# A graph network on one core: the record's terms moved from GpSimd to VectorE, the segment sums ahead of the edge net's matmul, and the destination passes with four buffers

## The chip, the cores and the metric

One core of a Trainium2 chip runs the whole program. The engines are TensorE (PE in the profile, its weight loads PEld), VectorE (DVE), ScalarE (ACT), GpSimd (POOL) and SyncE (SP), each with its own queue of instructions; they wait for each other by semaphores. The metric is the device time of one execution in microseconds, less is better. TensorE's clock is granted at one of two levels, 1.2 or 2.4 GHz; the profile shows the mean share.

## What is computed

A network of four graph layers over 12,500 nodes with 16 features and 412,500 edges. The parts that matter here:

```python
# layer 0, per edge; summed over the source node
msg = edge_vals[:, None] * xi * xj / (D + E_ * xi + H * xj)       # D 5.0, E_ 0.9, H 0.1
f = f + segment_sum(msg, edge_src, n)
# layer 1, twice: a message per edge, by its type, summed over the destination
agg = segment_sum(msg * norm[:, None], dst, n)
# layer 2: an edge net, then twice a message per edge, summed over the destination
w = relu(edgefeats @ fnet_w1 + fnet_b1) @ fnet_w2 + fnet_b2
m = einsum('ei,eio->eo', xj, w.reshape(-1, 16, 16)); agg = segment_sum(m, edge_dst, n)
# layer 3: the sources' features summed over the destination
agg = zeros_like(features).at[dst].add(x[src])
```

So there are five sums over the destination: two convolutions, two rounds of the edge net's messages and the last sum.

## The kernel before

The edges are first counted and sorted into records of 35 values, in rows of four edges each, by source block and destination block (up to 5.8 ms into the span; the change does not touch this). Then come:

**The first pass over the records** (from 5.8 to 8.5 ms). The 960 groups of 128 rows are taken in 240 units of four groups, in pairs with two sets of buffers. Per unit: SyncE loads the records (`unit_load`, L489). ScalarE casts the key that says which source row an edge wants (L763), copies the edge attributes, the norm, the type and the destination keys (L768 to L771) and the four node blocks (L775). VectorE compares the keys with a row of column numbers, which gives the one-hot matrices S0 (`unit_hots`, L1736). TensorE turns them (L1120), ScalarE copies the turned ones out (L781) and SyncE stores them in DRAM for all later passes; TensorE turns the attributes (L1124), gathers the source rows by matmul (L1133) and multiplies the attributes with the edge net's first weights (L1139); ScalarE applies the relu (L789) and SyncE stores the hidden rows. GpSimd (`unit_pair`, L631) works out where the record's key row goes (L639), the neighbour's features times the edge weight (L641), a running offset (L642), the place as an integer, twice (L643, L644) and 0.1 of the neighbour's features plus 5 (L645), and then scatters the key rows (L582). VectorE takes the gathered rows (`unit_body`, L1752): it adds their three parts (L1757), forms the divisor and the product (L1762, L1763), divides (L1766, L1767) and splits the message into three bf16 parts (L1770 to L1773). TensorE sums the messages by source with the one-hots (`unit_sum`, L1141), and VectorE takes these sums (`unit_keep`, L1744). The order of the work is written out by hand: every engine has its own loop over pairs of units (`loop_pairs`, L70), and `hold` (L353) is a wait on a semaphore. On TensorE a unit is turned, gathered and sent through the edge net (`unit_turn`, L1113), and the segment sum of the unit before comes last.

**Five passes over the edges.** Each has a source part, in which the sources' rows are gathered and turned into messages of three bf16 parts, scattered to DRAM in the order of the destinations, and a destination part, in which the 120 chunks of eight groups are summed. Each destination part (`dest_pass`, L534 on SyncE, L1262 on TensorE, L1884 on VectorE; `dest_keys`, L929 on ScalarE): SyncE loads a chunk's messages into one of two buffers MS, and in the first pass its key rows into KC; ScalarE casts the keys (first pass only, L937) and doubles them (L941); VectorE makes one-hots of them in two halves D (L1903); TensorE sums the messages with them, 16 matmuls per half (L1279); VectorE reduces the three parts of the sums out of PSUM into GR (`keep`, L1891). A load waits until its buffer's chunk of two before has been summed, TensorE's first half until VectorE has taken the sums of two chunks before. After a destination part, VectorE runs scans over GR, and the next layer follows.

Here is how VectorE's loop of a destination part sets its order:

```python
v.tensor_tensor(D[s]..., pair_cols(COL1B, 16, P), pair_keys(KD[h]..., 16, P), ALU.is_equal).then_inc(dst_hot, 1)
if s == 0 and not start:
    keep(k - 1, 1 - h)
```

## Time and profile before

| | |
|---|---|
| median of 3 runs | 20,117.51 us (20,080.78 to 20,123.74) |
| the profiled execution | 20,081.38 us, span 20,079.6 us |
| mean granted share of TensorE's clock | 0.723 |
| TensorE busy (matmul) | 10,832.0 us, 54% |
| VectorE busy | 14,912.6 us, 74% |
| ScalarE busy | 4,484.6 us, 22% |
| GpSimd busy | 10,330.4 us, 51% |
| transfers | 1802.64 MB, 90 GB/s on average |

The profile is of one execution. A busy share is an average over very different stages: the first pass and the destination parts are read by themselves, from the busy time of their stretch and from the order of time inside it. A row of the order of time gives the start in us, how long it lasted, the engine, the line, the operation with what it writes and reads, how many were merged, and in brackets the idle time before it and what ended that.

### The profile page before, as it was taken

The numbers are of one execution on the slowest core, as the hardware profiler recorded it, in microseconds if no ns is written. First come the engines' busy times: TensorE is split into PE (matmuls) and PEld (weight loads), VectorE is DVE, ScalarE is ACT, GpSimd is POOL, SyncE is SP. The second block draws the span as 40 slices with busy tenths as digits, with TensorE's granted clock in tenths as the row PEclk, the third lists the DMA queues.
The fourth block names the chain that finished last, engine by engine and source line by source line (L and its number), as shares of the span: only waits on it lengthen the run. The fifth ranks groups of instructions, "written<-read, shape, count | busy, mean of one in ns | idle before, by whom it ended". The sixth has DMA issues, their size and how long they took to land.

```text
span 20079.6 us, 448007 instructions
## 1 busy us (share of the span) xinstructions
PE 10832.0 (54%) x126768; PEld 7596.1 (38%) x126768; DVE 14912.6 (74%) x22546; ACT 4484.6 (22%) x15807; POOL 10330.4 (51%) x11351
## 2 busy tenths in 40 slices
PE   1634454444546666645644655577774777763224
PEld 1533344444434444445533555333333333332113
DVE  3846676776756666689967988899998899995007
ACT  0000000000014444433312332133331333322331
POOL 0026777777765555547721774155550455532771
PEclk9867888878765555578856887688885788875555
DMA  8001111111113332323342333322223222233344
GB/s 328 18 14 30 32 30 33 30 32 30 30 54 95 95 95 95 95 79 118 118 95 72 118 117 117 94 106 102 106 106 100 92 104 103 105 107 101 141 141 109
DMA packets 1540031, 1802.64 MB, mean 90 GB/s; under 512 B 1066442, under 2 KB 1250554, under 8 KB 1462394
## 3 DMA queue, kind: packets, MB, share of 16 engines
q1 hardware_dynamic: 1218394, 1339.64, 21.2%
q0 software_dynamic: 293936, 297.88, 4.7%
q10 hardware_dynamic: 27120, 157.58, 1.9%
q8 instruction: 339, 5.55, 0.1%
q14 instruction: 242, 1.98, 0.0%
HBM read 1135.91 MB, written 658.41 MB: 89 GB/s over the span
## 4 chain that ended last, share of the span: by engine, by line
issue 29%; POOL 28%; DVE 18%; PE 13%; DMA 4%; ACTq 3%; ACT 2%; DVEq 2%; SPq 0%; POOLq 0%
POOL rec_rows L582 13%; POOL msg_rows L582 12%; PE psW L1238 4%; ACTq L751 3%; DVE NORM L1876 3%; DVE hots L1903 3%; PE psW L1124 2%; PE psW L1139 2%; DMA hots<-msg_rows 2%; PE psM L1279 2%; DVE TA L1869 2%; DVE AR L1740 1%; POOL parts L667 1%; PE psM L1231 1%; PE psT L1120 1%
## 5 line engine op out<-in xcount | busy, mean ns | idle before, releaser
L582 POOL DMA_INDIRECT msg_rows<-parts,DPX x4800 | 4661.8, 971 | 2291.9 <-issue 1393.8
L582 POOL DMA_INDIRECT rec_rows<-big,PUT x3224 | 3183.7, 987 | 1046.8 <-issue 978.6
L1238 PE MATMUL psW<-FW,hids 64*128 64x512 f32 x7680 | 2656.8, 770 | 719.0 <-DVE NORM L1876 600.8
L1903 DVE TENSOR_TENSOR hots<-COL1B,KD 128x2048 bf16<-128x2048 bf16 x1200 | 1429.7, 1219 | 1519.5 <-ACT KD L941 1435.3
L1869 DVE TENSOR_REDUCE TA<-NORM 128x64 f32<-128x1088 f32 x1440 | 1836.0, 1275 | 0.0
L1876 DVE TENSOR_TENSOR NORM<-psW,AR 128x1024 f32<-128x1024 f32 x1440 | 1736.2, 1214 | 54.0 <-PE psW L1238 32.4
L1212 PE MATMUL psW<-TA,hots 128*128 128x128 bf16 x11520 | 976.5, 253 | 1107.7 <-ACT TA L818 1036.7
L582 POOL DMA_INDIRECT key_rows<-keys,DPX x960 | 957.0, 997 | 1184.4 <-ACT keys L771 945.0
L1279 PE MATMUL psM<-hots 128*128 128x48 bf16 x19200 | 957.3, 213 | 1105.9 <-DVE big L1891 504.9
L667 POOL TENSOR_TENSOR parts<-TB,parts 128x512 bf16<-128x512 f32 x480 | 559.2, 1165 | 1926.2 <-ACT parts L829 1921.3
L1848 DVE TENSOR_TENSOR hids<-psW,TB 128x512 f32<-128x512 f32 x1920 | 1302.9, 682 | 259.8 <-PE psW L1212 225.2
L1212 PEld LDWEIGHTS psW<-TA,hots 128*128 128x128 bf16 x11520 | 864.4, 115 | 1177.0 <-issue 1176.9
L1279 PEld LDWEIGHTS psM<-hots 128*128 128x128 bf16 x19200 | 834.7, 116 | 1230.7 <-issue 1227.5
L1840 DVE TENSOR_REDUCE TA<-hids 128x64 f32<-128x512 f32 x1920 | 1275.9, 675 | 0.0
L743 ACT CAST big<-ETYP 128x52 f32<-128x52 int32 x62 | 17.7, 286 | 5577.9 <-DMA rec_rows<-big,PUT 4024.7
L1072 PE MATMUL psH<-big,ID 128*128 128x294 f16 (+3 forms) x5638 | 760.2, 279 | 886.1 <-DVE hids L1683 886.1
L818 ACT COPY TA<-big 128x384 bf16 (+2 forms) x2400 | 824.3, 359 | 1668.2 <-issue 1628.2
L1059 PE MATMUL psT<-IDENTB,DHB 128*98 128x128 bf16 x3224 | 365.2, 243 | 1504.8 <-DVEq L1660 1439.4
L1238 PEld LDWEIGHTS psW<-FW,hids 64*128 64x128 f32 x7680 | 718.2, 220 | 822.3 <-issue 786.8
L660 POOL TENSOR_TENSOR TB<-TA,parts 128x512 f32<-128x512 f32 x240 | 276.9, 1154 | 1395.6 <-ACT parts L823 1395.1
L869 ACT COPY AR<-psM 128x64 f32<-128x64 f32 x1920 | 408.0, 212 | 2395.3 <-PE psM L1231 1929.7
L1212 PE MATMUL psW<-TB,hots 128*128 128x128 bf16 x11520 | 896.2, 246 | 68.5 <-ACT TB L818 64.8
(400 smaller groups left out, 25643.6 us busy)
## 6 DMA issues: line engine op xcount, KB each, us to landing
hots<-hot_rows SPq DMA_DIRECT2D x600, 1024.0 KB
hots<-msg_rows SPq DMA_DIRECT2D x600, 384.0 KB, 3.2
hot_rows<-hots SPq DMA_DIRECT2D x240, 512.0 KB, 4.1
hids<-hid_rows SPq DMA_DIRECT2D x240, 512.0 KB
msg_rows<-parts,DPX POOLq DMA_INDIRECT x4800
rec_rows<-TB ACTq DMA_DIRECT2D x4, 16800.0 KB, 102.4
TB<-rec_rows SPq DMA_DIRECT2D x240, 280.0 KB, 3.1
hid_rows<-hids SPq DMA_DIRECT2D x240, 256.0 KB, 2.1
```

The lines of the kernel that those rows point to most:

```text
L582: return nc.gpsimd.indirect_dma_start(out=rows[:, :], out_offset=bass.IndirectOffsetOnAxis(ap=idx, axis=0), in_=slot[:, c * w:(c + 1) * w] ...
L667: nc.gpsimd.tensor_tensor(mp[:, :, 2, :], RES.rearrange("p (c f) -> p c f", f=F), mp[:, :, 1, :], ALU.subtract).then_inc(rows_made, 1)
L818: nc.scalar.copy(RH[g % 4][:, 0:w], table[:, bass.ds(block * w, w)]).then_inc(rows_ready, 1)
L1072: return mm(region(a, n), w, over(v, n, NB), stop=False, skip_group_check=True, **kw)
L1212: last = mm(bank[:, q * P:(q + 1) * P], ST[h][:, c:c + P], RH[g % 4][:, part * P:(part + 1) * P], start=(part == 0), stop=(part == 2))
L1238: last = mm(psW[g % 2][:, b * 512:(b + 1) * 512], HT2[h][rows, g * P:(g + 1) * P], FW2[rows, :], start=True, stop=True)
L1279: last = mm(psM[:, h * 512 + (s * UG + g) * W3:h * 512 + (s * UG + g + 1) * W3], D[s][:, c:c + P], MS[h][:, m:m + W3], start=(q == 0), sto ...
L1840: v.tensor_reduce(M16[h][:, g * Q * F:(g + 1) * Q * F].rearrange("p (q o) -> p q o", q=Q), TMP[g % 4].rearrange("p (q o r) -> p q o r", q= ...
L1848: v.tensor_tensor(TMP[g % 4].rearrange("p (q o r) -> p q o r", q=Q, r=R), bank.rearrange("p (q o r) -> p q o r", q=Q, r=R), tn[:, g * Q:(g ...
L1869: v.tensor_reduce(M16[h][:, g * Q * F:(g + 1) * Q * F].rearrange("p (q o) -> p q o", q=Q), PROD[g % 4], AX.X, ALU.add).then_inc(m_reduced, 1)
L1876: v.tensor_tensor(PROD[g % 4][:, :, :, 0:F], psW[g % 2][:, :].rearrange("p (q o i) -> p q o i", q=Q, o=F), xs, ALU.mult).then_inc(w_read, 1)
L1903: v.tensor_tensor(D[s].rearrange("p (c k t) -> p c k t", c=16, t=2), pair_cols(COL1B, 16, P), pair_keys(KD[h][:, s * 16:(s + 1) * 16, :], ...
```

## The change

It does three things. (1) In the first pass GpSimd's six tensor instructions go. VectorE works out the places (and the running offset) at the start of a unit, casts the keys itself in place of ScalarE, forms 0.1 of the neighbour's features plus 5 behind the reductions, and multiplies the product of the features with the edge weight behind the reciprocal, in two steps; GpSimd keeps the scatters. (2) On TensorE the matmul of the edge net's first layer (`unit_hidden`) comes behind the segment sum of the unit before; its relu moves on ScalarE into the next unit, between the row copies and the copies of the turned one-hots; on SyncE the next record load comes ahead of the store of the hidden rows and waits for VectorE's product with the weight. (3) In the destination parts the messages have four buffers, two of them in `parts` (the keys too), and a load waits for the chunk four before; ScalarE copies the sums out of PSUM (KEPT) and GpSimd adds the three parts (PARTSUM, then GR); VectorE's reduction goes.

```diff
+        KEPT = [TA[:, h * 384:(h + 1) * 384] for h in range(2)]
+        PARTSUM = [TA[:, 768 + h * GC * F:768 + (h + 1) * GC * F].rearrange("p (g f) -> p g f", g=GC) for h in range(2)]
-        MS = [hots[:, 2048 + h * 768:2048 + (h + 1) * 768].bitcast(BF16) for h in range(2)]
+        MS = [t[:, o + h * 768:o + (h + 1) * 768].bitcast(BF16) for t, o in ((hots, 2048), (parts, 0)) for h in range(2)]
...
@@ SyncE, first pass @@
+                    if not last:
+                        hold(sp, "sp", unit_rows, u + 1)
+                        hold(sp, "sp", unit_copied, u + 1)
+                        unit_load(t + 1, s)
                     hold(sp, "sp", hid_relu, u + 1)
                     sp.dma_start(hid_rows[bass.ds(t, 1), :, s * 512:(s + 1) * 512].rearrange("a p x -> p (a x)"),
                                  HTU[s]).then_inc(hid_put[s], 16)
-                    if not last:
-                        hold(sp, "sp", unit_terms, u + 1)
-                        hold(sp, "sp", unit_hot, u + 1)
-                        hold(sp, "sp", unit_copied, u + 1)
-                        unit_load(t + 1, s)
...
@@ SyncE, destination part @@
-                        if not first:
-                            hold(sp, "sp", dst_summed, 2 * k - 2 + n * 2 * NCH)
+                        if not first:
+                            hold(sp, "sp", dst_summed, 2 * k - 6 + n * 2 * NCH)
...
@@ GpSimd, first pass @@
-                    pst.do(nc.gpsimd.tensor_tensor(WHERE[s], rec[:, :, 0, F + 5], moving, ALU.add))
-                    pst.did(nc.gpsimd.tensor_tensor(four(XJW[s]), rec[:, :, :, 0:F], rec[:, :, :, F + 2].unsqueeze(3).to_broadcast([P, UG, Q, F]), ALU.mult))
...
+                    hold(pool, "pool", unit_copied, t * 2 + s + 1)
+                    hold(pool, "pool", places_ready, t * 2 + s + 1)
                     for g in range(UG):
                         scatter(key_rows, SUB, KR[s], g, DPX[s][:, g:g + 1]).then_inc(key_put[s], 16)
...
@@ GpSimd, destination part (new) @@
+                        hold(pool, "pool", sums_moved, k + (1 + n * NCH))
+                        nc.gpsimd.tensor_tensor(PARTSUM[h], kept[:, :, 0, :], kept[:, :, 1, :], ALU.add).then_inc(parts_added, 1)
+                        hold(pool, "pool", parts_added, k + (1 + n * NCH))
+                        nc.gpsimd.tensor_tensor(GR[:, bass.ds(k * GC, GC), :], PARTSUM[h], kept[:, :, 2, :], ALU.add).then_inc(sums_kept, 1)
...
@@ ScalarE, destination part (new) @@
+            def keep(n, k, h, first):
+
+                hold(act, "act", dst_summed, k * 2 + (2 + n * 2 * NCH))
+                if not first:
+                    hold(act, "act", sums_kept, k + (n * NCH - 1))
+                nc.scalar.copy(KEPT[h], psM[:, h * 512:h * 512 + GC * W3]).then_inc(sums_moved, 1)
...
                         nc.scalar.copy(KD[h][:, :, :], doubled(DKB[:, sl], GC * Q)).then_inc(keys_doubled, 1)
+                        if not (first and b == 0):
+                            keep(n, k - 1, 1 - h, first and n == 0 and b < 3)
...
@@ TensorE, first pass, pair of units @@
                 unit_turn(u + 1, 1, first, False)
                 unit_sum(u, 0, first)
+                unit_hidden(u + 1, False)
...
@@ VectorE, first pass @@
+                st.do(v.tensor_copy(SKB.rearrange("p (g q) t -> p g q t", g=UG), REC2[s][:, :, :, F + 3].unsqueeze(3).to_broadcast([P, UG, Q, 2])))
...
+                st.do(v.tensor_tensor(DPX[s][:, 0:UG], rec[:, :, 0, F + 5], GOFF[:, s * UG:(s + 1) * UG], ALU.add))
+                st.did(v.tensor_copy(DPOS[:, bass.ds(u * UG, UG)], DPX[s][:, 0:UG]))
+                st.did(v.tensor_scalar(GOFF[:, s * UG:(s + 1) * UG], GOFF[:, s * UG:(s + 1) * UG], float(GC * P), None, ALU.add))
+                st.settle()
+                dve.sem_inc(places_ready, 1)
...
+                st.did(v.tensor_scalar(four(DN), xj, 0.1, 5.0, ALU.mult, ALU.add))
                 st.settle()
                 dve.sem_inc(unit_read, 1)
-                hold(dve, "dve", unit_terms, u + 1)
-                st.did(v.scalar_tensor_tensor(out=DN, in0=XI, scalar=0.9, in1=DNA[s], op0=ALU.mult, op1=ALU.add))
-                st.did(v.tensor_tensor(MM, XI, XJW[s], ALU.mult))
+                st.did(v.scalar_tensor_tensor(out=DN, in0=XI, scalar=0.9, in1=DN, op0=ALU.mult, op1=ALU.add))
+                st.did(v.tensor_tensor(four(MM), four(XI), xj, ALU.mult))
+                st.settle()
+                st.did(v.reciprocal(DN, DN))
+                st.did(v.tensor_tensor(four(MM), four(MM), rec[:, :, :, F + 2].unsqueeze(3).to_broadcast([P, UG, Q, F]), ALU.mult))
                 st.settle()
                 dve.sem_inc(unit_rows, 1)
-                st.do(v.reciprocal(DN, DN))
...
@@ VectorE, destination part @@
-                            if s == 0 and not start:
-                                keep(k - 1, 1 - h)
```

In program order, VectorE's part of a unit in the first pass, from the one-hots (AR) to the division (TA holds the gathered rows, the divisor and the product; TB the record; keys the cast key, and before also GpSimd's terms). Before:

```order
L1740 TENSOR_TENSOR AR<-COL1B,keys 128x2048
L1757 TENSOR_REDUCE TA<-psM 128x128 x2
L1762 SCALAR_TENSOR_TENSOR TA<-TA,keys 128x256
L1763 TENSOR_TENSOR TA<-TA,keys 128x256
L1766 RECIPROCAL TA<-TA 128x256
L1767 TENSOR_TENSOR TA<-TA 128x256
```

And now:

```order
L1776 TENSOR_TENSOR DPX<-TB,GOFF 128x4
L1777 COPY DPOS<-DPX 128x4
L1778 TENSOR_SCALAR GOFF<-GOFF 128x4
L1759 CAST keys<-TB 128x32
L1760 TENSOR_TENSOR AR<-COL1B,keys 128x2048
L1785 TENSOR_REDUCE TA<-psM 128x128 x2
L1789 TENSOR_SCALAR TA<-TB 128x256
L1792 SCALAR_TENSOR_TENSOR TA<-TA 128x256
L1793 TENSOR_TENSOR TA<-TA,TB 128x256
L1795 RECIPROCAL TA<-TA 128x256
L1796 TENSOR_TENSOR TA<-TA,TB 128x256
L1799 TENSOR_TENSOR TA<-TA 128x256
```

Four instructions stand ahead of the one-hots, one behind the reductions and one behind the reciprocal.

TensorE's end of a unit in the first pass (the attributes turned, the two halves of the gather, the edge net's matmul on keys and FW, the segment sum on parts and AR). Before:

```order
L1124 MATMUL psW<-IDENT,keys 52x128 x4
L355 REGISTER_ALU
L1133 MATMUL psM<-TA,hots 128x48 x8
L1133 MATMUL psM<-TB,hots 128x48 x8
L1139 MATMUL psW<-keys,FW 128x512
L1148 MATMUL psW<-parts,AR 128x49 x16
```

And now:

```order
L1136 MATMUL psW<-IDENT,keys 52x128 x4
L1145 MATMUL psM<-TA,hots 128x48 x8
L1145 MATMUL psM<-TB,hots 128x48 x8
L1162 MATMUL psW<-parts,AR 128x49 x16
L1153 MATMUL psW<-keys,FW 128x512
```

The sum of the unit before stands ahead of the edge net's matmul.

GpSimd's end of the second convolution's source part and what follows (parts and DPX are the messages' parts and their places). Before:

```order
L667 TENSOR_TENSOR parts<-TB,parts 128x32x16
L582 DMA msg_rows<-parts,DPX 245760x192 x8
L76 REGISTER_ALU
L76 COMPARE_AND_BRANCH
L660 TENSOR_TENSOR TB<-TA,parts 128x512
```

And now:

```order
L652 TENSOR_TENSOR parts<-TB,parts 128x32x16
L584 DMA msg_rows<-parts,DPX 245760x192 x8
L78 REGISTER_ALU
L78 COMPARE_AND_BRANCH
L675 TENSOR_TENSOR TA<-TA 128x128
L677 TENSOR_TENSOR big<-TA 128x128
```

Between the two source parts GpSimd now has the destination part's two adds per chunk.

## Rows read from the trace of the kernel before

**Rows 1.** Busy time by stage: length, PE, PEld, DVE, ACT, POOL, clock, DMA share, GB/s.
```profile
5812.00:8534.00 2722.00, 1673.45 (x13888) 1108.21 (x13888) 1771.13 (x3108) 1148.49 (x3597) 1457.57 (x2399) 0.57 0.31 95
10203.00:10735.00 532.00, 190.80 (x3824) 165.84 (x3824) 339.10 (x359) 54.91 (x238) 0.00 (x0) 0.50 0.47 91
12388.00:12733.00 345.00, 190.67 (x3827) 165.81 (x3825) 336.82 (x357) 28.61 (x117) 0.00 (x0) 0.50 0.52 135
```

**Rows 2.** Groups in the first pass: count | busy us, mean ns | idle before, releasers.
```profile
L1740 DVE TENSOR_TENSOR AR<-COL1B,keys 128x2048 bf16<-128x2048 bf16 x240 | 294.7, 1228 | 657.6 <-ACT keys L763 657.6
...
L789 ACT ACTIVATE hids<-psW,FB 128x512 f32<-128x512 f32 x239 | 164.3, 687 | 529.6 <-PE psW L1139 529.6
```

**Rows 3.** Order of time, VectorE, one unit of the first pass.
```profile
7016.47 1.23 DVE L1740 TENSOR_TENSOR AR<-COL1B,keys 128x2048 bf16<-128x2048 bf16 x1 [4.33 <-ACT keys L763]
7017.95 1.02 DVE L1757 TENSOR_REDUCE TA<-psM 128x128 f32<-128x384 f32 x2 [0.26 <-DVE AR L1740]
...
7020.14 1.75 DVE L1766 RECIPROCAL TA<-TA 128x256 f32<-128x256 f32 x1
...
7022.79 0.42 DVE L1771 TENSOR_TENSOR TA<-TA,parts 128x256 f32<-128x256 f32 x1
...
7024.97 0.15 DVE L1748 COPY big<-psW 128x4 f32 x1
7025.95 1.23 DVE L1740 TENSOR_TENSOR AR<-COL1B,keys 128x2048 bf16<-128x2048 bf16 x1 [0.82 <-ACT keys L763]
```

**Rows 4.** Order of time, VectorE, destination part of the second pass.
```profile
12600.79 0.56 DVE L1891 TENSOR_REDUCE big<-psM 128x384 f32 x1
...
12603.68 0.56 DVE L1891 TENSOR_REDUCE big<-psM 128x384 f32 x1
12604.15 2.35 DVE L1903 TENSOR_TENSOR hots<-COL1B,KD 128x2048 bf16<-128x2048 bf16 x2
```

**Rows 5.** Order of time, VectorE and ScalarE, destination part of the first pass.
```profile
10443.17 0.24 ACT L941 COPY KD<-keys 128x64 bf16 x1 [0.28 <-ACT keys L937]
10443.76 1.23 DVE L1903 TENSOR_TENSOR hots<-COL1B,KD 128x2048 bf16<-128x2048 bf16 x1 [3.43 <-ACT KD L941]
...
10451.53 0.22 ACT L937 CAST keys<-hots 128x32 f32 x1 [5.36 <-DMA hots<-key_rows]
10452.61 1.23 DVE L1903 TENSOR_TENSOR hots<-COL1B,KD 128x2048 bf16<-128x2048 bf16 x1 [3.14 <-ACT KD L941]
```

**Rows 6.** A scaled and shifted tile on VectorE: count, ns least/median/most, times, form.
```profile
L1380 DVE TENSOR_SCALAR TA<-H x1: 977/977/977, 28.9 to 28.9; 128x1568 f32<-128x1568 f32 x1
```

**Rows 7.** The second cast of the message's parts on VectorE, all units.
```profile
L1772 DVE CAST parts<-TA x240: 295/619/623, 5829.0 to 8539.5; 128x256 bf16<-128x256 f32 x120
```

**Rows 8.** Order of time, GpSimd and VectorE, first unit; GpSimd beside rows 3.
```profile
5811.52 0.20 POOL L639 TENSOR_TENSOR keys<-TB,GOFF 128x4 f32<-128x4 f32 x1 [11.77 <-DMA TB<-rec_rows]
5811.80 0.64 POOL L641 TENSOR_TENSOR keys<-TB 128x256 f32<-128x256 f32 x1
5811.84 1.68 DVE L1740 TENSOR_TENSOR AR<-COL1B,keys 128x2048 bf16<-128x2048 bf16 x1 [3.53 <-ACT keys L763]
5812.54 1.07 POOL L642 TENSOR_SCALAR GOFF<-GOFF 128x4 f32<-128x4 f32 x1
...
7022.97 0.75 POOL L641 TENSOR_TENSOR parts<-TB 128x256 f32<-128x256 f32 x1
```

**Rows 9.** Order of time, TensorE, one unit of the first pass.
```profile
7005.09 0.58 PE L1120 MATMUL psT<-IDENTB,AR 128*128 128x128 bf16 x4 [2.10 <-DVE AR L1740]
...
7010.64 2.04 PE L1139 MATMUL psW<-keys,FW 52*128 52x512 f32 x2 [0.32 <-ACT keys L785]
```

**Rows 10.** The record loads of the first pass (L490).
```profile
DMA to landing us min/median/max: 2.8/3.1/3.9
```

**Rows 11.** ScalarE's copy out of PSUM in the last source part.
```profile
L901 ACT CAST parts<-psM x480: 479/479/482, 18415.0 to 19626.5; 128x384 bf16<-128x384 f32 x160
```

**Rows 12.** Order of time, TensorE, destination part of the second pass.
```profile
12602.63 0.80 PE L1279 MATMUL psM<-hots 128*128 128x48 bf16 x16 [0.32 <-DVE hots L1903]
```

More of the change, by code:

```diff
@@ L43 @@
 CPAIRS = NCH // 2
+DEEP = 4
+QUADS = NCH // DEEP
 NSUB = NG * P
@@ L551, in dest_pass @@
                         sp.wait_ge(key_put[h], 16 * UG * NCH)
-                loop_pairs(sp, pair, end=CPAIRS)
+                loop_pairs(sp, quad, end=QUADS)
             for n, name in enumerate(NAMES):
@@ L754, in _, with relu @@
             XPF = XP.rearrange("p j a k -> p (j a k)")
+            def relu(u, s, stores):
+                hold(act, "act", hid_done, u + 1)
+                if not isinstance(stores, int) or stores > 1:
+                    hold(act, "act", hid_put[s], stores * 16 - 16)
+                nc.scalar.activation(HTU[s], psW[1][:, 512:1024], ACT.Relu, bias=FB1[:, 0:1]).then_inc(hid_relu, 1)
             def unit_pair(t, first):
@@ L760, in unit_pair @@
                     hold(act, "act", unit_in[s], t * 16 + 16)
-                    if not first:
-                        hold(act, "act", unit_hot, u - 1)
-                    nc.scalar.copy(SKB[s].rearrange("p (g q) t -> p g q t", g=UG), REC2[s][:, :, :, F + 3].unsqueeze(3).to_broadcast([P, UG, Q, 2]))\
-                        .then_inc(unit_keys, 1)
                     if not first:
@@ L776, in unit_pair @@
                     last.then_inc(rows_ready, 1)
+                    if not (first and s == 0):
+                        relu(u - 1, 1 - s, t + s)
                     if not first:
@@ L800, in _ @@
             act.wait_ge(tables_made, 1)
-            loop_pairs(act, unit_pair, end=NCH)
+            unit_pair(0, True)
+            unit_pair(1, False)
+            with act.Fori(2, NCH) as t:
+                unit_pair(t, False)
+            relu(2 * NCH - 1, 1, NCH)
             act.wait_ge(scans_done, 1)
@@ L1161, in unit_pair @@
                 unit_sum(u + 1, 1, first)
+                if not last:
+                    unit_hidden(u + 2, False)
             unit_turn(0, 0, True, True)
+            unit_hidden(0, True)
             loop_pairs(pe, unit_pair, end=NCH - 1)
@@ L1263, in dest_pass, with quad @@
                 per = 32 if n == 0 else 16
-                base = 0 if n == 0 else 32 * CPAIRS + (n - 1) * 16 * CPAIRS
-                def pair(t, first):
-                    for h in range(2):
-                        k = t * 2 + (h + n * NCH)
+                base = 0 if n == 0 else 32 * QUADS + (n - 1) * 16 * QUADS
+                def quad(t, first):
+                    for b in range(DEEP):
+                        h = b % 2
+                        k = t * DEEP + (b + n * NCH)
                         for s in range(2):
@@ L1271, in pair @@
                             if s == 0:
-                                hold(pe, "pe", ms_in[h], t * per + (per + base))
-                                if not (first and n == 0):
-                                    hold(pe, "pe", sums_kept, k - 1)
+                                hold(pe, "pe", ms_in[b], t * per + (per + base))
+                                if not (first and n == 0 and b < 2):
+                                    hold(pe, "pe", sums_moved, k - 1)
                             for g in range(UG):
```

92 lines of the change are left out of this document (39 added, 53 removed).

## The prediction

> **What bounds the kernel now.** I read the busy shares by stage first, then the waits and the order of time on VectorE inside the two stages that the change touches. The table by stage [rows 1] shows the first pass over the records at 2722 us for its 240 units, 11.34 us each, the first destination pass at 532 us for 120 chunks, 4.43 each, and a later destination pass at 345 us (there are four such). Everything else of the 20,080 us is outside the diff, so I leave it as it is.
>
> In the first pass no engine is full: per unit TensorE is busy 6.97 us, ScalarE 4.79, VectorE 7.38, GpSimd 6.07 [rows 1]. What ends VectorE's waits is ScalarE's cast of the selection keys at L763: 657.6 us before the 240 one-hots of L1740 [rows 2]. That cast is late because ScalarE handles one unit after the other, and at the end of each it waits for the edge net's matmul, 529.6 us in all, to apply its relu at L789 [rows 2]; at each pair of units it also reads block numbers. Where VectorE does not wait for ScalarE, its unit takes 9.48 us from one-hot to one-hot (7016.47 to 7025.95) [rows 3]; 0.82 of that lies before the second one-hot, with the loop's branch in it, which every other unit lacks, so I take 9.28 as the mean. The remaining 2.06 us of the 11.34 is the wait.
>
> In a later destination pass VectorE never rests: one-hot, the reduction that takes the sums out of PSUM, one-hot, and again, 2.89 us from reduction to reduction [rows 4]. Two one-hots in a row take 2.35, and as each is 1.22 long the second starts 1.13 after the first: neighbours on VectorE overlap by about 0.08. In the first destination pass VectorE instead waits 3.1 to 3.4 us per two chunks for the keys, because ScalarE waits 5.36 us for the key rows to land [rows 5]; two chunks take 8.85 us there (10443.76 to 10452.61). Two buffers let the loads start only when a chunk has been summed.
>
> **First pass, VectorE.** Added per unit: the three instructions for the places, four elements wide. The copy L1748 of that width lasts 0.15 [rows 3]; three make 0.46, and with a wait for the last key scatter, a wait between the first two and a signal I add 0.26, which is what stands between L1740 and L1757 for two waits: 0.72. The cast of the keys, 32 elements, 0.15 to 0.20, and a wait: 0.22. The scaled neighbour term, 256 elements: between 0.15 for 4 elements [rows 3] and 0.98 for 1568 [rows 6] a line gives 0.29, less 0.08 of overlap 0.21; were it as slow as a two-input instruction (0.42, L1771) it would be 0.34. The product with the edge weight: 0.42 less 0.08, 0.34. A wait for GpSimd's terms goes: 0.11, half of the 0.26. Sum 1.38.
>
> Removed: GpSimd's tensor work. L1772's cast takes 0.62 in the median and 0.295 at its shortest [rows 7]; the cast follows L1771, which ends at 7023.21 [rows 3], and GpSimd's 256-element product runs at just that time, from 7022.97 to 7023.72 [rows 8]. Nothing but scatters is left on GpSimd, so 0.32 comes back. Net 1.06, and VectorE's unit is 10.34 us.
>
> Does anything else hold it? On TensorE one unit runs from the first transposition at 7005.09 to the end of the edge net's matmul at 7012.68 [rows 9], 7.6 us with the waits on ScalarE's copies; the segment sum, 16 matmuls like a destination half's, adds 0.80 [rows 12] and the relu, now between the row copies and the first copies of the turned one-hots, 0.69 [rows 2]: 9.1, under 10.34. The edge net's matmul moves behind the sum and so behind a wait for VectorE's message, but VectorE asks for the next gather only a whole unit later. ScalarE's block reads lie in that slack. SyncE's record load is moved ahead of the store of the hidden rows, and waits for the end of the weight product instead of GpSimd's terms: the cast 0.26, 3.67 from the one-hot to the reciprocal (7016.47 to 7020.14 [rows 3]) and 0.10 for the scaled term less the dropped wait, 1.75, the product 0.34, a signal 0.10: 6.2 us after the key cast starts, plus 0.15 to issue and 3.1 to land [rows 10], 9.5 in all, 0.8 short of the unit. GpSimd has four scatters of about 1 us left. So 1.00 us per unit, 240 us in all.
>
> **Destination passes.** VectorE loses the reduction, 0.47 per chunk of its line, which would leave 2.26. ScalarE takes the sums out of PSUM (0.48, from the copy of the same shape at L901 [rows 11]), and GpSimd adds the three parts with two instructions of 128 elements. Such an instruction alone is 0.20 for 4 elements and 0.64 for 256 [rows 8], so 0.42 for 128. It is not free of VectorE. The one-hot of the first pass, the same form as those here, took 1.68 us at 5811.84 and not 1.23, 0.45 more: GpSimd's product of 0.64 had started 0.04 before it. And GpSimd's 4-element instruction behind it took 1.07 and not 0.23, ending 0.09 after the one-hot [rows 8]. Each waits for the other. With VectorE full of one-hots, each add will first wait for one to end and then hold the next. The price: a 4-element GpSimd instruction that has waited ends 0.09 after the VectorE instruction, a 256-element one 0.51 after (7023.72 against the end of L1771 at 7023.21) [rows 3, 8], so 0.30 for 128; and the held one-hot ended 1.08 after GpSimd's product (5813.52 against 5812.44). From one-hot end to one-hot end that is 1.38 and not 1.13, and a chunk is 2.76. Bounds: nothing held, 2.33 (ScalarE's line, below), and each add holding its whole 0.42, 3.10. I take 2.76, which comes from rows of the same instructions. Gain 0.13 over 480 chunks: 62 us.
>
> The Trainium skill states in "SBUF — State Buffer", section "Who interferes with whom", that a VectorE instruction with two SBUF inputs and a GpSimd instruction that reads SBUF exclude each other for the whole instruction. By that the chunk would be 3.10 and the later passes slower than now; the row of 1.68 agrees that the one waits for the other, but the one-hot lost less than the whole of the product.
>
> In the first destination pass four buffers start a load three chunks ahead. SyncE's two issues per chunk and a landing even 1 us later than the 3.1 of the records then fit into four chunks, and the transfers' share of 0.47 at 4.43 us [rows 1] is 2.1 us of work per chunk. What remains is ScalarE's line: behind the sum (0.80 on TensorE and about 0.2 around it [rows 12]) come the copy out of PSUM 0.48, the cast 0.22, a wait of 0.28, the doubling 0.24 and 0.35 until the one-hot starts (10443.41 to 10443.76) [rows 5], with two more waits 2.87; two one-hots follow, 2.76: 5.63 for two chunks, 2.82. I take 2.85. Gain 1.58 over 120 chunks: 190 us. In the later passes the cast and its wait are missing, 2.3 and 2.35 for two chunks, 2.33 each: no bound when the adds hold the one-hots. At the end of each pass the last copy and adds cost about 1.2 us more, 6 in all.
>
> **Sum.** 240 + 190 + 62 - 6 = 486 us. Against the profiled execution's 20,081 us that is 19,595; the median of the runs shown stands 36 us higher, so I say 19,630.
>
> **Rivals.** (a) *The adds slip past.* VectorE's neighbours overlap, so GpSimd might get its turns in the small waits for the sums. Chunks of 2.33, and 2.6 in the first pass: 240 + 269 + 220 - 6 = 723 us, 19,395. The two held instructions speak against it. (b) *The whole instruction is held*, 3.10 and 3.15: 240 + 154 - 101 - 6 = 287 us, 19,830. For it, the adds read with a stride; against it, the 0.45 out of 0.64. (c) *The first pass gains nothing*, since its pace may be set by TensorE and ScalarE as a ring and not by the key cast: 190 + 62 - 6 = 246 us, 19,870. Against it, the 9.1. Together with (b) 47 us would be left, 20,070. (d) *Slower.* The record load is now asked for only after the weight product, and the next key cast waits for it. From 3.9 us to landing the load sets the unit; the trace has 2.8 to 3.9 [rows 10]. From 6.0 us a unit is 12.4 and the whole change is lost; at 6.5, with the stores of the turned one-hots and the hidden rows in the same queue, 12.9, which makes 20,081 + 374 - 246, about 20,245 with the 36.
>
> **How the numbers follow.** Forecast 0.51 (by itself 19,540 to 19,720: the unit 0.25 us off, or the adds' hold 0.05 off per add), (a) 0.17, (b) 0.16, (c) 0.08, (b) with (c) 0.03, (d) 0.05. The range from 19,400 to 19,870 takes in the forecast, (b) and about half of (a) and of (c); some 0.2 is outside. A measurement here tells 0.2%, 40 us, from no change. Faster by more: 0.51 + 0.17 + 0.16 + 0.08 = 0.92; (b) with (c) lies at that border and counts as the same, 0.03; slower 0.05.
>
> **What would show it.** In the first pass: no wait for a key cast of ScalarE before the one-hots, the cast L1772 (now L1804) at 0.30 throughout, 10.3 us per unit whatever clock TensorE is granted. In a later destination pass: one-hots of about 1.4 in place of 1.22, GpSimd's adds of up to 1.5, chunks near 2.76, no wait for landing in the first. One-hots of 1.22 throughout would mean (a), of 1.6 (b); 11 us per unit with VectorE waiting for TensorE (c), for the record load (d). A time above 19,880 would make the forecast wrong as a whole.

## The result, and the profile after

The changed kernel takes 19,757.22 us (median of 4 runs, 19,754.38 to 19,775.13), beside 20,114.53 for the kernel before in the same session: a ratio of 0.9827, interval 0.981 to 0.9844. The forecast was 19,630 in a range of 19,400 to 19,870. The profiled execution has a span of 19,756.9 us, 322.7 less than before, where the sum had 486.

The table by stage of the changed kernel (columns as in [rows 1]): first pass, first destination part, second destination part.

```profile
5852.00:8460.00 2608.00, 1645.06 (x13904) 1089.12 (x13904) 1949.07 (x4548) 1101.30 (x3359) 1085.38 (x957) 0.60 0.36 99
10130.00:10470.00 340.00, 191.61 (x3840) 166.61 (x3840) 329.23 (x242) 103.69 (x360) 288.91 (x240) 0.50 0.75 143
12093.00:12452.00 359.00, 191.36 (x3840) 166.42 (x3840) 328.66 (x240) 77.60 (x241) 296.97 (x253) 0.50 0.52 133
```

The windows are cut by eye, so I measured each stage from its first one-hot to its last:

| stage | before | after | gained | forecast |
|---|---|---|---|---|
| start of the span to the first one-hot | 5811.8 | 5852.4 | -40.6 | 0 |
| first pass, 240 units | 2714.1 | 2597.2 | 116.9 | 240 |
| destination part 1 | 530.7 | 333.5 | 197.2 | 190 |
| destination parts 2 to 5 | 1467.9 | 1405.2 | 62.7 | 62 |
| all the rest | | | -13.5 | -6 |

The destination parts came out near the forecast; behind the start of a part a chunk takes 2.80 us on average in all five. The first pass gave half, and something ahead of it, in code that the change does not touch, took 41 us.

The first pass: a unit is 10.87 us and not 10.34. The waits of VectorE there (who waited for whom: us, times, longest):

```profile
DVE keys L1759 <- DMA TB<-rec_rows: 191.8, 151, 3.5
```

The wait for ScalarE's keys [rows 2] is gone, and the cast L1804, the former L1772 [rows 7], is 0.29 us each time. VectorE now waits for the record load. The order of time of the changed kernel, with the load (SPq L493), GpSimd's key scatters (L584) and VectorE's key cast (L1759):

```profile
7000.87 0.97 POOL L584 DMA_INDIRECT key_rows<-keys,DPX  x1 [4.50 <-DVEq L1780]
...
7002.15 1.78 POOL L584 DMA_INDIRECT key_rows<-keys,DPX  x1 [0.30 <-issue]
...
7005.51 0.97 POOL L584 DMA_INDIRECT key_rows<-keys,DPX  x1 [0.30 <-issue]
7007.17 0.36 DVE L1796 TENSOR_TENSOR TA<-TA,TB 128x256 f32<-128x256 f32 x1
7007.95 0.41 SPq L493 DMA_DIRECT2D TB<-rec_rows  x1
7012.18 0.18 DVE L1759 CAST keys<-TB 128x32 bf16<-128x32 f32 x1 [0.44 <-DVE GOFF L1778]
...
7017.32 0.97 POOL L584 DMA_INDIRECT key_rows<-keys,DPX  x1 [0.30 <-issue]
7017.80 0.36 DVE L1796 TENSOR_TENSOR TA<-TA,TB 128x256 f32<-128x256 f32 x1
7018.54 0.41 SPq L493 DMA_DIRECT2D TB<-rec_rows  x1
...
7023.06 0.18 DVE L1759 CAST keys<-TB 128x32 bf16<-128x32 f32 x1 [1.13 <-DMA TB<-rec_rows]
```

The load is asked for behind the weight product (L1796), as the prediction had it. The last scatter starts 2.44 us ahead of the first of these two loads and 1.22 ahead of the second; in the kernel before it is 5.8 in the median. So the two units of a pair (two parities below) differ: one goes at VectorE's own pace, 10.54 us in the median with the loop's branch in it, and the next, 11.08, waits for the load. The time from a load's issue to its landing, least, median and most, over all 240 loads of the changed kernel ([rows 10] has it for the kernel before, whose trace holds the landing of 120 of the 240 loads, those of one parity):

```profile
DMA to landing us min/median/max: 2.9/4.0/5.7
```

The third destination part of the changed kernel (14,850 to 15,180 us) by groups; columns as in [rows 2]:

```profile
L1930 DVE TENSOR_TENSOR hots<-COL1B,KD 128x2048 bf16<-128x2048 bf16 x235 | 322.1, 1410 | 20.9 <-PE psM L1298 20.8
L675 POOL TENSOR_TENSOR TA<-TA 128x128 f32<-128x128 f32 x117 | 146.8, 1255 | 23.7 <-ACT TA L936 19.9
L677 POOL TENSOR_TENSOR big<-TA 128x128 f32 (+1 forms) x117 | 131.8, 1127 | 32.4 <-POOL TA L675 32.4
```

The one-hots are 1.41 us (median 1.40) where they were 1.22, and the adds 1.1 to 1.3. Of the 20.9 us of VectorE's waits 14.4 are one wait at the start of the part. The prediction put an add alone at 0.42; the last of a part, beside which VectorE runs nothing, has 0.45:

```profile
15187.00 0.45 POOL L677 TENSOR_TENSOR big<-TA 128x128 f32 x1 [0.29 <-POOL TA L675]
```

### The profile page after: what moved, and what is told of

Read it like the earlier page. It is cut to its first block, busy times and chain, and to the rows that moved or that the text cites. A ratio compares the mean times of both kernels' runs of the same rounds, so it can differ in the third digit from the quotient of the medians.

```text
span 19756.9 us, 450365 instructions
## 1 busy us (share of the span) xinstructions
PE 10889.3 (55%) x126768; PEld 7579.8 (38%) x126768; DVE 15043.0 (76%) x23386; ACT 4682.3 (24%) x16167; POOL 11430.5 (58%) x11111
## 4 chain that ended last, share of the span: by engine, by line
issue 29%; POOL 26%; DVE 22%; PE 12%; DMA 4%; ACTq 2%; DVEq 2%; ACT 1%; SPq 0%; POOLq 0%
POOL msg_rows L584 12%; POOL rec_rows L584 12%; PE psW L1256 6%; DVE hots L1930 3%; DMA TB<-rec_rows 3%; PE psM L1298 3%; DVE NORM L1908 2%; ACTq L750 2%; PE psM L1249 2%; DVE AR L1760 1%; POOL parts L652 1%; DVE TA L1901 1%; DVE TYPB L1908 1%; DVE big L1830 1%; DVE big L1505 1%
## 5 line engine op out<-in xcount | busy, mean ns | idle before, releaser
L584 POOL DMA_INDIRECT msg_rows<-parts,DPX x4800 | 4665.4, 972 | 1938.7 <-issue 1392.4
L584 POOL DMA_INDIRECT rec_rows<-big,PUT x3224 | 3224.4, 1000 | 1042.4 <-issue 977.6
L1256 PE MATMUL psW<-FW,hids 64*128 64x512 f32 x7680 | 2743.3, 793 | 535.4 <-DVE NORM L1908 369.5
L1930 DVE TENSOR_TENSOR hots<-COL1B,KD 128x2048 bf16<-128x2048 bf16 x1200 | 1643.3, 1409 | 1353.7 <-ACT KD L950 1250.9
L584 POOL DMA_INDIRECT key_rows<-keys,DPX x960 | 1089.2, 1135 | 1535.4 <-DVEq L1780 1299.0
L1908 DVE TENSOR_TENSOR NORM<-psW,AR 128x1024 f32<-128x1024 f32 x1440 | 1742.4, 1216 | 49.8 <-PE psW L1256 40.7
L1084 PEld LDWEIGHTS psH<-big,ID 128*128 128x128 f16 x5638 | 489.2, 105 | 1118.5 <-issue 1003.9
L1249 PEld LDWEIGHTS psM<-TA,hots 128*128 128x128 bf16 x11520 | 365.2, 98 | 1428.2 <-issue 1428.2
L1071 PEld LDWEIGHTS psT<-IDENTB,DHB 128*98 128x98 bf16 x3224 | 267.2, 143 | 1588.5 <-issue 1534.8
```

What stands on the lines that cost most here:

```text
L584: return nc.gpsimd.indirect_dma_start(out=rows[:, :], out_offset=bass.IndirectOffsetOnAxis(ap=idx, axis=0), in_=slot[:, c * w:(c + 1) * w] ...
L1084: return mm(region(a, n), w, over(v, n, NB), stop=False, skip_group_check=True, **kw)
L1249: last = mm(psM[:, g % 2 * 512 + q * 2 * F:g % 2 * 512 + (q + 1) * 2 * F], ST[h][:, c:c + P], RH[g % 4][:, part * 2 * F:(part + 1) * 2 * F ...
L1256: last = mm(psW[g % 2][:, b * 512:(b + 1) * 512], HT2[h][rows, g * P:(g + 1) * P], FW2[rows, :], start=True, stop=True)
L1908: v.tensor_tensor(PROD[g % 4][:, :, :, 0:F], psW[g % 2][:, :].rearrange("p (q o i) -> p q o i", q=Q, o=F), xs, ALU.mult).then_inc(w_read, 1)
L1930: v.tensor_tensor(D[s].rearrange("p (c k t) -> p c k t", c=16, t=2), pair_cols(COL1B, 16, P), pair_keys(KD[h][:, s * 16:(s + 1) * 16, :], ...
```

## The experiments

Ratios are to the kernel before, timed in the same session each time. "Unit" and "chunk" are read from one-hot to one-hot, "landing" is the time from a load's issue to its landing.

**The two halves of the change by themselves.** e1 keeps the first pass of the change and leaves the destination parts as they were; e2 the other way round. The lines that tell them apart:

```diff
 e1
-MS = [t[:, o + h * 768:o + (h + 1) * 768]... for t, o in ((hots, 2048), (parts, 0)) for h in range(2)]
+MS = [hots[:, 2048 + h * 768:2048 + (h + 1) * 768].bitcast(BF16) for h in range(2)]
-                dest_sums(n)
...
 e2
-                    hold(pool, "pool", places_ready, t * 2 + s + 1)
+                    pst.do(nc.gpsimd.tensor_tensor(WHERE[s], rec[:, :, 0, F + 5], moving, ALU.add))
...
```

> Only the first pass is changed (parts 1 and 2 of the change), the destination parts are as before. Theory (the parts add up): the unit of the first pass is 10.87 us as in the whole change, so about 117 us less than before from the first one-hot to the last, destination parts 2.89 and 4.45 us per chunk, total about 19,990 to 20,010. Rival (the parts hinder each other): the unit is another than 10.87. Side question: the record pass, which no part touches, ended 40 us later in the profile of the whole change; if that is chance, the first one-hot starts anywhere from 5810 to 5860 here; if it comes with the first pass's code, at 5850 again.

> Only the destination parts are changed (part 3), the first pass is as before. Theory (the parts add up): chunks of 2.80 us in all five passes, 197 us less in the first and some 60 in the other four together, total about 19,855. Rival: the first pass's changes are what makes the destination parts what they are; then the chunks differ from 2.80.

Measured: e1 19,946.74 us, 0.9937 (0.992 to 0.9953), unit 10.79, load landing 4.0 us on average, destination parts as before, first one-hot at 5804. e2 19,882.52 us, 0.9905 (0.9889 to 0.9922), chunk 2.80, unit 11.35, landing 3.1, first one-hot at 5849. So the late landing belongs to the first pass's edit, and the 41 us ahead of the pass come with the destination part's.

**Asking for the load sooner.** The weight product is put ahead of the reciprocal:

```diff
-st.did(v.reciprocal(DN, DN))
 st.did(v.tensor_tensor(four(MM), four(MM), rec[:, :, :, F + 2]..., ALU.mult))
 st.settle()
 dve.sem_inc(unit_rows, 1)
+st.do(v.reciprocal(DN, DN))
 st.do(v.tensor_tensor(MM, MM, DN, ALU.mult))
```

> The whole change, but the product with the edge weight stands ahead of the reciprocal, so that the next record load is asked for some 1.6 us earlier. Theory (the record load has become what ends VectorE's wait: 0.80 us per unit before the key cast, landing 4.0 us): the wait goes, the unit falls from 10.87 to about 10.15 us (0.1 for a wait that is no longer hidden), total 150 to 180 us below the whole change, 19,580 to 19,610. Rival (the unit is set elsewhere, by the ring through TensorE's sum and edge net, and the load only happens to come last): unit 10.7 to 10.9, total within 40 us of the whole change.

Measured: 19,669.25 us, 0.9798 (0.9782 to 0.9815), unit 10.57. VectorE's wait for the load falls from 191.8 to 25.8 us, but the load, asked for 1.6 us sooner in VectorE's order, lands later: 4.8 us on average, 6.5 at most. Now the last scatters' packets fall into the load itself. The time is neither the theory's nor the rival's, and with so little wait left it is not the load that keeps the unit at 10.57: the new order costs VectorE time of its own. From the start of the first of the two, product and reciprocal, to the next instruction it is 2.37 us where it was 2.18, 0.20 more in each unit.

**The stores behind the load.** SyncE issues them only once the load has landed:

```diff
 unit_load(t + 1, s)
+hold(sp, "sp", unit_in[s], t * 16 + 32)
```

> The whole change, but SyncE waits for the record load to land before it issues the stores of the hidden rows and of the turned one-hots that stand behind it in its queue. Theory (these stores, issued 0.7 and 1.3 to 1.8 us behind the load, make it land at 3.5 to 4.6 us in place of 3.1): landing returns to 3.1, the wait before the key cast falls from 0.80 to 0.2 us or less per unit, total 80 to 150 us below the whole change. Rival (the load lands late for another reason, the key scatters or the memory): landing stays at 4.0 and the total within 40 us of the whole change. Third: the stores themselves are then late, and ScalarE waits for its buffers; the unit gets longer than 10.87.

Measured: 19,719.7 us, 0.9823 (0.9807 to 0.984), unit 10.80, landing 3.94. With no store beside it the load is as late as ever: the stores are not the cause.

**What the load's packets show.** A load is 512 packets of 560 bytes. Their median is 29 ns in the kernel before, in the changed one and in e4; the mean is 34.9, 58.1 and 56.3, because a few stall: in the changed kernel 5.6% of them take over 60 ns, 546 on average, most in the load's first microsecond. So I sorted the loads of every run by the time from the last packet of a scatter to the load's first packet. Mean landing in us (number of loads):

| run | 0.3 to 0.8 us | 1.3 to 2.5 us | over 2.5 us |
|---|---|---|---|
| before | | 3.55 (3) | 3.09 (102) |
| after | 4.67 (98) | 3.67 (91) | 3.17 (23) |
| e1 | 4.48 (105) | 3.57 (93) | 3.09 (15) |
| e4 | 4.50 (100) | 3.46 (98) | 2.96 (12) |
| e5 | | 3.34 (70) | 3.02 (127) |
| e10 | 5.10 (91) | 3.80 (69) | 3.24 (47) |
| e11 | 5.10 (88) | 3.78 (74) | 3.24 (44) |

The loads are those issued from 6,000 to 8,400 us. The order is the same in every run, though the runs' own orders differ; the three such loads of the kernel before (3.2, 3.6 and 3.9) have gaps of 2.5, at the border. The size is not quite the same: in e10 and e11 (below), with short gaps, it is some 0.5 above the others, and why is open. Where scatter packets fall inside the load it is 4.8 us (211 loads of e3). The next runs move the scatters.

**Scatters behind the load.** e5 is the changed kernel, e6 the early rows, each with

```diff
...
 hold(pool, "pool", places_ready, t * 2 + s + 1)
+if not last:
+    hold(pool, "pool", unit_in[s], t * 16 + 32)
 for g in range(UG):
...
```

> The changed kernel with one wait more on GpSimd: in the first pass the four key scatters of a unit go out only once the record load that is asked for in that unit has landed (they were free to go before it). Theory: the load lands at 4.1 us instead of 3.1 because the scatters' packets are written just ahead of it (the last of them ends 0.5 us before the load's first packet in one parity and 1.8 us in the other, with landings of 4.5 and 3.5 us; 4.6 us before in the kernel before, with 3.1 us). With the scatters behind it the load lands at 3.1 to 3.4 us, VectorE's wait for it falls from 0.80 us a unit to under 0.15, the unit from 10.87 to 10.1 to 10.3, and the run takes 19,580 to 19,630 us. Rival: the load is slow for another reason (queues that lie idle ahead of it, where before a store of the hidden rows ran 0.7 us ahead): landing 3.9 to 4.1, unit 10.8 to 10.9, 19,720 to 19,760 us.

> The weight product ahead of the reciprocal (the load is asked for sooner) and the scatters behind the load, both. Theory (scatters in front of the load make it slow): landing 3.1 to 3.5 us instead of 4.8, no wait for it left; the unit is VectorE's own work, 10.07 plus some 0.1 to 0.2 that the reordered pair costs (the weight product is 0.44 us where it was 0.36), 10.15 to 10.3 us, 19,590 to 19,630 us, no better than the late scatters alone. Rival (the load is slow for another reason): landing 4.0 to 4.8, unit 10.55, 19,670 us.

Measured: e5 20,015.07 us, 0.9973 (0.9963 to 0.9983); e6 19,837.13 us, 0.9882 (0.9866 to 0.9899). The landings are what the theory said, 3.17 and 3.18 on average, but the times are not: units of 12.04 and 11.28. The reason stands in e5's waits of ScalarE and VectorE, the first pass:

```profile
ACT keys L773 <- DMA key_rows<-keys,DPX: 1403.4, 235, 10.2
```

```profile
DVE keys L1762 <- PE psW L1165: 498.0, 231, 6.4
```

The wait holds a unit's scatters until the load of the unit after next; there are two key buffers, so ScalarE's copy into one waits 6.0 us per unit for the scatters to leave it, and VectorE waits 2.1 us per unit for TensorE's sum. I had seen to the load and not to who waits for the scatters.

**The addresses a unit sooner**, so that the scatters may go with the next unit's landing (the weight product early as in e3):

```diff
 unit_hots(u + 1, 1 - s, t + s, start)
+unit_places(u + 1, 1 - s, t + s, first and s == 0)
...
+    hold(pool, "pool", unit_in[1 - s], t * 16 + 16 + 16 * s)
...
```

> The weight product ahead of the reciprocal, as in the earlier run with early rows, and besides: VectorE works out a unit's addresses right behind that unit's own one-hots, a unit sooner, and GpSimd sends the scatters of a unit when the next unit's record load has landed, still a full unit ahead of the copies on ScalarE that need their buffer again (the run with the late scatters had them a unit later than that, and ScalarE waited 6 us a unit for them). Theory (the load lands late because scatters end right ahead of it): scatters start at the landing, the last one is issued about 7 us behind the load and 3 us ahead of the next, landings of 3.1 to 3.4 us, no wait of VectorE or ScalarE for either, and a unit that is VectorE's own work, 10.1 to 10.3 us: 19,560 to 19,620 us. Rival (VectorE comes to the load an address step sooner, 1 us, and what it gains it waits): unit 10.5 to 10.6 and 19,660 to 19,680 us.

Measured: 19,840.33 us, 0.9874 (0.9857 to 0.989), unit 11.28, and landings of e9 of

```profile
DMA to landing us min/median/max: 3.0/5.2/8.1
```

Worse than both theories. Scatters tied to a landing are late when the landing is late: they then start 6.1 us behind the load, the last of them 0.45 ahead of the next, which lands later still. The kernel settles in the bad state of this loop.

**No scatters.** The test of the cause: the key rows are not written at all, so the destination parts then sum by keys of zero.

```diff
-for g in range(UG):
-    scatter(key_rows, SUB, KR[s], g, DPX[s][:, g:g + 1]).then_inc(key_put[s], 16)
+pool.sem_inc(key_put[s], 16 * UG)
```

> The changed kernel without the key scatters of the first pass (the places and keys are still worked out; the key rows stay zero, so the destination parts add up nothing that means anything). It shows the first pass with a record load that nothing is written ahead of. Over the runs so far, loads whose first packet comes within 0.8 us of a scatter's last packet land at 4.5 to 5.2 us, within 1.3 to 2.5 us at 3.4 to 3.8, later at 2.9 to 3.2. Theory: landing 2.9 to 3.1 us, no wait of VectorE for the load, and the unit is what VectorE has to do, 10.87 less 0.80, 10.0 to 10.15 us: 239 units by 0.72 to 0.87, 19,550 to 19,590 us. If the load's landing is not the scatters' doing: 3.9 to 4.1, unit 10.8 and 19,740 to 19,770 us. If another wait takes the place of this one (the sums on TensorE, ScalarE's copies): landing 3.1 but a unit of 10.4 or more, 19,650 us or more.

Measured: 19,604.36 us, 0.9766 (0.975 to 0.9783), landing 3.06. The key cast of VectorE in e12 (groups, the first pass, columns as in [rows 2]):

```profile
L1758 DVE CAST keys<-TB 128x32 bf16<-128x32 f32 x235 | 42.6, 181 | 105.7 <-DVE GOFF L1777 105.2 <-DMA TB<-rec_rows 0.5
```

The wait for the load is gone, 0.5 us in all, and the unit is 10.345 us: the prediction's 10.34. The expectation's 10.0 to 10.15 was too low, since I had taken off the whole wait of 0.80; 105.2 us in 235 units, 0.45 each, are a pause ahead of the cast that the wait for the load had covered in part. Between the changed kernel and e12 nothing else of VectorE's unit differs: its other instructions start at the same distances in the median, within 0.01 us.

**GpSimd in the destination parts.** e7 puts two memsets in the place of the adds, so the sums are left out of its result; e8 has one add in the place of two and leaves out the third part:

```diff
 e7
-nc.gpsimd.tensor_tensor(PARTSUM[h], kept[:, :, 0, :], kept[:, :, 1, :], ALU.add)
+nc.gpsimd.memset(PARTSUM[h], 0.0)
...
 e8
-nc.gpsimd.tensor_tensor(PARTSUM[h], kept[:, :, 0, :], kept[:, :, 1, :], ALU.add)
...
+nc.gpsimd.tensor_tensor(GR[:, bass.ds(k * GC, GC), :], kept[:, :, 0, :], kept[:, :, 1, :], ALU.add)
```

> The changed kernel whose two GpSimd additions for each chunk of the destination parts are replaced by two memsets of the same 128 elements: the segment sums are left out of the result. Tells whether the one-hots of the destination parts are held up by GpSimd's reads and writes of SBUF or by anything that GpSimd runs there. Theory A (held by operations that read two inputs): one-hots back at 1.22 us, chunk 2.33 to 2.45 us, 480 us off the destination parts, near 19,250 to 19,320 us. Theory B (any GpSimd access holds them): one-hots stay near 1.3 to 1.4, chunk 2.6 to 2.8. Theory C (it is not GpSimd at all, a chunk is set by the chain over ScalarE's copy): chunk 2.8, no change.

> The changed kernel with one GpSimd addition for each chunk of the destination parts instead of two (the third part is left out of the sums). If each addition costs the VectorE line a hold of its own, half of what the two cost goes: the chunk falls from 2.80 to about 2.56 us (2.33 is VectorE's own row), 1,200 chunks by 0.24 us, 19,470 us. If only the second addition (the one that waits for the first) holds a one-hot, or the chain sets the chunk: 2.75 to 2.80 and 19,740 us.

Measured: e7 19,589.51 us, 0.9761 (0.9744 to 0.9777); e8 19,655.81 us, 0.9794 (0.9778 to 0.9811). One-hots of 1.22 in both, and chunks of 2.62 in both (2.67 on average): not 2.33 to 2.45, and not 2.56. The groups of e7, then the order of time of e8:

```profile
L1930 DVE TENSOR_TENSOR hots<-COL1B,KD 128x2048 bf16<-128x2048 bf16 x195 | 230.2, 1221 | 30.8 <-PE psM L1298 30.8
...
L675 POOL MEMSET TA<- 128x128 f32 x97 | 19.9, 205 | 204.6 <-ACT TA L936 204.6
```

```profile
15001.15 2.36 DVE L1928 TENSOR_TENSOR hots<-COL1B,KD 128x2048 bf16<-128x2048 bf16 x2 [0.50 <-PE psM L1296]
...
15001.91 0.48 ACT L934 COPY TA<-psM 128x384 f32<-128x384 f32 x1 [2.04 <-PE psM L1296]
...
15002.73 1.09 POOL L675 TENSOR_TENSOR big<-TA 128x128 f32 x1 [1.76 <-ACT TA L934]
15002.83 1.63 PE L1296 MATMUL psM<-hots 128*128 128x48 bf16 x32 [1.18 <-ACT TA L934]
15003.77 2.36 DVE L1928 TENSOR_TENSOR hots<-COL1B,KD 128x2048 bf16<-128x2048 bf16 x2 [0.26 <-PE psM L1296]
```

e7 has the one-hots of its theory A and the chunk of B; e8 lies between its two. VectorE waits for TensorE here: a one-hot buffer goes round in 1.22 for the one-hot (from 15001.15), 0.46 until TensorE starts (15002.83), 0.82 for the first 16 of 32 matmuls and 0.12 until VectorE writes it again (15003.77), 2.62 in all. (The row of TensorE names ScalarE's copy as what ended its wait. By the program a chunk's matmuls need the copy of two chunks before, which had long been done; the copy that ended at 15002.39 is that of the chunk before.) A single add falls into that wait and costs nothing.

**Four one-hot buffers**, with both adds:

```diff
-D = [hots[:, s * 1024:(s + 1) * 1024].bitcast(BF16) for s in range(2)]
+D = [t[:, s * 1024:(s + 1) * 1024].bitcast(BF16) for t in (hots, hids) for s in range(2)]
...
-hold(dve, "dve", dst_summed, u - 1)
+hold(dve, "dve", dst_summed, u - 3)
...
```

> The changed kernel with four buffers for the one-hots of a destination chunk instead of two, so that VectorE may be four halves ahead of TensorE. Reading of the last two runs: without GpSimd's adds, or with one of them, a chunk takes 2.62 us at one-hots of 1.22, and VectorE waits for TensorE: a buffer's round (one-hot 1.22, about 0.5 until TensorE's first matmul, 0.8 for the sixteen, 0.1 back) sets it. With both adds, if that round with its longer one-hots sets the chunk as well, more buffers bring it from 2.80 to 2.5 or 2.6 (600 chunks by 0.2 to 0.3: 19,580 to 19,640 us). If the adds hold VectorE each for a time of its own whenever it does not wait, the one-hots get no shorter and the chunk stays at 2.73 to 2.80, 19,720 to 19,760 us; holds that now fall into the waits could even make it longer, 2.85 or more.

Measured: 19,790.12 us, 0.9854 (0.9837 to 0.987), no gain. The round is no longer a bound, and the adds take the time themselves: the one-hots of e10 are longer and leave no gap (the 18.1 us are waits at the start of the part).

```profile
L1930 DVE TENSOR_TENSOR hots<-COL1B,KD 128x2048 bf16<-128x2048 bf16 x111 | 159.0, 1471 | 18.1 <-ACT KD L950 18.1
L1930 DVE TENSOR_TENSOR hids<-COL1B,KD 128x2048 bf16<-128x2048 bf16 x110 | 157.1, 1467 | 0.0
```

A chunk is 2.79 us, so from one-hot to one-hot 1.39, and with VectorE full an add holds it for 0.26 (1.39 less the 1.13 of [rows 4]).

**The edge net's matmul ahead of the sum again** on TensorE:

```diff
-unit_sum(u, 0, first)
 unit_hidden(u + 1, False)
...
+unit_sum(u, 0, first)
```

> The changed kernel with the edge net's matmul again ahead of the segment sum on TensorE: this part of the change alone undone. Theory: what VectorE waits for between units is the record load, not the sum; TensorE is idle 1.7 to 2.0 us ahead of the sum, and the edge net's matmul of 1.5 to 1.9 us mostly fits in there; unit 10.8 to 10.95, 19,740 to 19,790 us. Rival: the sum comes later by the matmul's time, VectorE's one-hots wait for it: unit 11.2 or more, 19,840 us or more.

Measured: 19,786.17 us, 0.9853 (0.9836 to 0.9869), unit 11.05. VectorE waits for the sum 11.1 us in the whole pass. But e10, whose first pass is that of the changed kernel line by line, has 11.05 too, and e7 and e8 have 10.78 and 10.79: the pace of this loop of loads and scatters moves by some 0.15 either way between the profiled executions. What this part of the change is worth lies within that, and is open.

The best of the versions that leave nothing out is e3, 0.9798 (0.9782 to 0.9815), beside 0.9827 (0.981 to 0.9844) of the change: 0.0029 of 20,100 us, some 58 us, with intervals that just overlap.

## Why the prediction was right or wrong

**VectorE's unit of 10.34: right as a sum, with luck in its terms.** With the load on time it is 10.345 (e12). The cast's 0.32 came back, but the places and the key cast, put at 0.72 and 0.22, take 1.2 us, most of the excess being the pause ahead of the cast. VectorE in e12:

```profile
7009.37 0.16 DVE L1775 TENSOR_TENSOR DPX<-TB,GOFF 128x4 int32<-128x4 f32 x1 [0.71 <-DVE big L1767]
7009.69 0.17 DVE L1776 COPY DPOS<-DPX 128x4 int32 x1 [0.16 <-DVE DPX L1775]
7009.77 0.16 DVE L1777 TENSOR_SCALAR GOFF<-GOFF 128x4 f32<-128x4 f32 x1
7010.37 0.18 DVE L1758 CAST keys<-TB 128x32 bf16<-128x32 f32 x1 [0.44 <-DVE GOFF L1777]
7010.58 1.22 DVE L1759 TENSOR_TENSOR AR<-COL1B,keys 128x2048 bf16<-128x2048 bf16 x1
```

Two smaller misses make up for these 0.28 us: the stretch from L1767 to the places is 0.64 on the average of the two parities, where the mean of 9.28 had 0.77 for it, and the rest of the unit did not grow, where the terms had 0.12.

**"9.5 in all, 0.8 short of the unit": the step that failed.** The path from key cast to load was right, 6.36 us (7012.18 to 7018.54) against 6.35; the landing was taken from [rows 10] as 3.1, and it is 4.1. Those rows were read in a kernel in which the scatters' packets end over 2.5 us ahead of nearly every load, 4.4 in the median. The change puts them closer: the load is asked for sooner and the unit is shorter, so the gap is 0.5 and 1.8 us in the two parities. I counted GpSimd's four scatters by their length on GpSimd alone and did not ask what their packets meet. That cost 10.87 less 10.34, 0.53 us a unit, 123 to 127 us: the whole of what the first pass fell short; as the same first pass had units of 10.78 to 11.05 in e7, e8 and e10, the size holds to some 0.15 us. e12 shows the cause by leaving the scatters out, e5 by moving them, and e4 excludes the stores. It is the wait of rival (d), at its own border of 3.9 us and with a fifth of its price; but the stores, which (d) names, are not its cause.

The Trainium skill, "DMA: Bandwidth & Descriptors", section "Latency and other measured facts", has the access latency of HBM at 0.2 us on average and 2 at high load. The stalled packets lie between the two, 546 ns on average and the longest 1.8 us in the median load of the parity that lands later, beside 29 ns for the median packet; what a stalled packet waits for, no run here shows. The Trainium skill, the same page, section "Specifications", says that transfers under 512 bytes are done by read-modify-write; the scattered key rows are 16 bytes each, in packets of 128. No run here varied their size, so why these scatters weigh so much on the load is not shown.

**Destination parts: right in the hold, nearer in the sum than in the steps.** Later parts: 2.80 us a chunk against 2.76, one-hots of 1.40, adds up to 1.3. The price of a held one-hot, 0.25 per add, is 0.26 in e10. So a typical chunk gained 0.10 and not 0.13; that the four parts still gave 62.7 us comes in part from the third of them all, whose chunks before averaged 2.99 behind its start. (The working's "0.47, which would leave 2.26" is no subtraction: 2.89 less 0.47 is 2.42, and 2.26 is two one-hots back to back.) First part: 2.80 against 2.85, but not by ScalarE's line, which was put at 2.82: in e7 the first part has 2.67. By the Trainium skill, "SBUF — State Buffer", section "SBUF: two separate sides", the two exclude each other for the whole instruction. That was rival (b) at 3.10; the trace has 2.80, and an add that takes 0.45 alone costs VectorE 0.26. The Trainium skill says in the section "Who interferes with whom" of that page that a GpSimd instruction which only writes does not meet such a VectorE instruction, and the trace agrees: e7's memsets took 0.205 us, and its one-hots 1.22.

**The lower bound of 2.33 was wrong.** Rival (a) could not have come: with no add at all a chunk is 2.62 (e7, 2.67 on average), because a one-hot buffer's round through TensorE sets it. I had checked ScalarE's line against VectorE's, and not the buffers between VectorE and TensorE. So of the two adds' cost only 0.13 us a chunk shows, 2.80 against 2.67. No run had four one-hot buffers and no adds, so how far a chunk would then fall is not shown.

**Not foreseen: 41 us in the record pass**, ahead of all that the change touches. GpSimd's group of record scatters, on the page of the kernel before and of the changed one:

```profile
L582 POOL DMA_INDIRECT rec_rows<-big,PUT x3224 | 3183.7, 987 | 1046.8 <-issue 978.6
```

```profile
L584 POOL DMA_INDIRECT rec_rows<-big,PUT x3224 | 3224.4, 1000 | 1042.4 <-issue 977.6
```

Each of 3224 identical instructions is 13 ns longer, 40.7 us in all. Every run with GpSimd's adds in the destination parts has it, with one add or two; before, e1 and e7 (memsets) do not (987, 986 and 990). So it comes with the adds, 4 ms and more before the first of them runs; why, stays open.

**The median.** I added 36 us for the distance of profile and median before; after the change there is none (19,757.22 against 19,758.72), which makes the forecast's own miss 163 us by the profile and 127 by the median: 123 and 41 as above, and a few small ones that cancel. So 36 us of the nearness by the median is luck. The result lies outside the band that the forecast had for itself, 19,540 to 19,720; the wide range, drawn to take in other rivals, holds it.

## What to carry to other kernels

The landing time of a load is no constant of its shape: read it with the distance to the scatters ahead of it, and when a change shortens the loop around both, work that distance out anew. Before a wait is moved to give a transfer room, ask who waits for what is moved (e5), and whether the new trigger feeds on the lateness it should cure (e9). Where two engines hand buffers to and fro, the buffer's round is a lower bound of its own, and it hides costs that lie in its wait.

## What was not expected of the hardware

Small scatters slow a large load issued behind them by half or more: about 3.1 us with over 2.5 us between them, 4.5 to 5.1 with under 0.8. And GpSimd's indirect transfers in a loop that no edit touched took 13 ns more each, 1.3%, when other instructions stood later in its program.
